# A transformer block on eight cores: the closing layernorm of a token block moved behind the next block's attention loop

**Profiler page.** One profiled execution on the slowest core, in us unless ns is written; L12 is line 12 of the kernel. 1 busy time (PEld: TensorE's weight loads), 2 busy tenths in 40 slices (PEclk: granted clock), 3 DMA queues, 4 the chain that ended last, 5 costly groups with the idle time before them and its releaser, 6 DMA issues.

```text
span 8488.9 us, 86084 instructions; the slowest of 8 cores (8440.5 to 8488.9 us)
## 1 busy us (share of the span) xinstructions
PE 4744.4 (56%) x24896; PEld 2642.4 (31%) x24896; DVE 3448.8 (41%) x6804; ACT 2762.2 (33%) x4129; POOL 1386.5 (16%) x1172
## 2 busy tenths in 40 slices
PE   0065555555656655555556555555565655555555
PEld 0033333333333333333323333333333433333332
DVE  1222444444432444444442244444443244444444
ACT  0022333333332333333332233333333233333333
POOL 1000122222210111111120022221121011221111
PEclk9976777777777777777777677777777766777777
DMA  5500111111121111111120011111112011111111
GB/s 171 186 21 35 51 52 55 53 50 52 50 72 40 43 53 50 50 53 50 51 76 25 35 50 50 50 50 51 52 53 75 16 65 50 50 53 55 53 50 45
DMA packets 124030, 475.62 MB, mean 56 GB/s; under 512 B 14742, under 2 KB 14999, under 8 KB 119467
## 3 DMA queue, kind: packets, MB, share of 16 engines
q1 hardware_dynamic: 104876, 386.22, 14.3%
q0 software_dynamic: 18688, 83.90, 2.8%
HBM read 419.72 MB, written 50.33 MB: 55 GB/s over the span
## 4 chain that ended last, share of the span: by engine, by line
DVE 32%; PE 26%; ACT 24%; issue 10%; DMA 4%; DVEq 2%; POOL 1%; ACTq 1%; SPq 0%; POOLq 0%
DVE poolF L929 6%; ACT poolF L230 4%; ACT poolF L924 3%; ACT poolF L919 3%; DVE poolF L933 3%; DVE poolF L937 3%; DVE poolF L217 2%; ACT poolF L941 2%; ACT poolF L945 2%; DVE poolF L810 2%; PE psT L261 2%; DVE poolF L952 2%; DMA poolF<-w_d 2%; PE psA L432 2%; PE psB L432 2%
## 5 line engine op out<-in xcount | busy, mean ns | idle before, releaser
L261 PE MATMUL psT<-idb,poolB 128*128 128x128 bf16 x1536 | 194.4, 307 | 1686.9 <-ACT poolB L780 588.8
L948 POOL TENSOR_TENSOR poolF<-poolF 128x512 f32<-128x512 f32 x512 | 650.2, 1270 | 2710.4 <-ACT poolF L945 2106.9
L929 DVE TENSOR_SCALAR poolF<-poolF 128x512 f32<-128x512 f32 x512 | 547.2, 1069 | 1239.0 <-ACT poolF L924 1239.0
L941 ACT ACTIVATE poolF<-poolF,cb 128x512 f32<-128x512 f32 x512 | 418.2, 817 | 1247.8 <-DVE poolF L937 1247.4
L261 PEld LDWEIGHTS psT<-idb,poolB 128*128 128x128 bf16 x1536 | 150.0, 139 | 1744.6 <-issue 1744.6
L598 PE MATMUL psG<-lnf,wa 128*128 128x256 bf16 x2048 | 355.6, 332 | 566.4 <-ACT poolB L604 560.4
L956 POOL TENSOR_TENSOR poolF<-poolF 128x512 f32<-128x512 f32 x512 | 656.9, 1283 | 74.3 <-POOL poolF L948 1.3
L830 PE MATMUL psA<-w2b,poolB 128*128 128x512 bf16 x1024 | 465.4, 454 | 220.5 <-DVE poolB L815 219.6
L908 PE MATMUL psF<-lnf,w1sb 128*128 128x256 bf16 x3584 | 484.4, 294 | 16.6 <-ACT poolF L924 16.6
L830 PE MATMUL psB<-w2b,poolB 128*128 128x512 bf16 x1024 | 466.7, 456 | 0.0
L830 PE MATMUL psC<-w2b,poolB 128*128 128x512 bf16 x1024 | 460.9, 450 | 0.0
(11 more groups left out here) (177 smaller groups left out, 8092.0 us busy)
## 6 DMA issues: line engine op xcount, KB each, us to landing
w2b<-wsc SPq DMA_DIRECT2D x512, 512.0 KB, 3.5
yout<-poolF SPq DMA_DIRECT2D x64, 512.0 KB, 2.7
xbuf<-xin SPq DMA_DIRECT2D x48, 512.0 KB, 4.0
xbuf<-xin POOLq DMA_DIRECT2D x48, 512.0 KB, 4.9
poolF<-w_d SPq DMA_DIRECT2D x16, 512.0 KB
poolF<-w_d POOLq DMA_DIRECT2D x16, 512.0 KB, 6.8
poolF<-w_d SPq DMA_DIRECT2D x8, 1024.0 KB
poolF<-w_d POOLq DMA_DIRECT2D x8, 1024.0 KB, 7.0
```

Source lines behind the costliest of these rows:

```text
L261: ttok = p.emit("T", lambda tt, src_slot=src_slot, dc=dc: tt.transpose(psT[:, dc * 128:(dc + 1) * 128], in_=poolB[:, src_slot + dc * 128:s ...
L929: xi4t = p.emit("V", lambda v, SL_A=SL_A, SL_B=SL_B: v.tensor_scalar(out=pf(SL_B, 512), in0=pf(SL_A, 512), scalar1=4.0, scalar2=4.0 * M1, ...
L941: y0t = p.emit("S", lambda s_, SL_E=SL_E, SL_D=SL_D: s_.activation(out=pf(SL_E, 512), in_=pf(SL_D, 512), func=AF.Gelu, scale=cb[:, CB_1:CB ...
L948: dtk = p.emit("G", lambda g_, SL_A=SL_A, SL_F=SL_F, SL_E=SL_E: g_.tensor_tensor(out=pf(SL_A, 512), in0=pf(SL_F, 512), in1=pf(SL_E, 512), ...
```

**Starting point.**

- time, median of 3 runs: 8498.95 us (8486.24 to 8511.23)
- the profiled execution: 8490.5 us, slowest core's span 8488.9 us
- cores: 8440.5 to 8488.9 us, granted TensorE clock 0.737 to 0.742 of full speed
- TensorE (PE) busy: 4744.4 us, 56%
- VectorE (DVE) busy: 3448.8 us, 41%
- ScalarE (ACT) busy: 2762.2 us, 33%
- GpSimd (POOL) busy: 1386.5 us, 16%
- chain that ended last: DVE 32%, PE 26%, ACT 24%, issue 10%, DMA 4%

**Computes.**

```python
def attn(x):
    Q, K, V = (heads(W, b) for W, b in ((Wq, bq), (Wk, bk), (Wv, bv)))
    Qf = relu(Q * norm @ P.T) + 1e-06
    Kf = relu(K * norm @ P.T) + 1e-06
    KV = einsum('bhnf,bhnd->bhfd', Kf, V)
    Ksum = Kf.sum(axis=2)
    denom = einsum('bhnf,bhf->bhn', Qf, Ksum) + EPS
    out = einsum('bhnf,bhfd->bhnd', Qf, KV) / denom[..., None]
    return out.transpose(0, 2, 1, 3).reshape(B, N, D_MODEL) @ Wo.T + bo

def ffn(x):
    h = pwlin_gelu(float2fix(x @ w1 + b1))
    return float2fix(h @ w2 + b2)

x = x + layernorm(attn(layernorm(x)))
x = x + layernorm(ffn(layernorm(x)))
```

**Change tried.**

`emit_final` is cut in two. Its first part (bias product, rounding of both halves into `XI2`) stays ahead of the attention loop; the rest (statistics, normalisation, sum, store) becomes a function `rest`, called behind the attention loop in the order of emission and ahead of the output projection. The store of half 1 is issued by GpSimd instead of SyncE. At the end of a sequence both parts are called one after the other. `emit_prologue`, which normalised and transposed the next block's input at step 3 of the FFN loop, is cut into `emit_prologue_norm`, called at step 1, and `emit_prologue_tr`, called at step 3. The load of that input is emitted just ahead of the loop, where it came first in step 0.

```diff
--- before.py
+++ after.py
@@ -344,7 +344,8 @@
         pending_final = None
         for b in range(min(BCORE, DBG_NSEQ) if DBG_PHASE >= 2 else 0):
             if pending_final is not None:
-                fin_seq = pending_final()
+                fin_seq, _frest = pending_final()
+                _frest()
                 pending_final = None
             else:
                 fin_seq = []
@@ -568,8 +569,7 @@
                 txb = p.tok("YX2")
                 return txa, txb
 
-            def emit_prologue(g8, txa, txb):
-                lnf_done = []
+            def emit_prologue_norm(g8, txa, txb):
                 pbg = list(state["psT_guard"])
                 ln1_ntoks = []
                 for t in range(2):
@@ -582,8 +582,14 @@
                         scale=lnstats[:, kidx:kidx + 1]),
                         waits=[txa if t == 0 else txb, kv_ready] + pbg, inc=True)
                     ln1_ntoks.append(ntok)
-                    lnf_done = transpose_tile(slotB, 0, 256, t, ntok)
-                return ln1_ntoks, lnf_done
+                return ln1_ntoks
+
+            def emit_prologue_tr(ln1_ntoks):
+                lnf_done = []
+                for t in range(2):
+                    slotB = LN1TM + t * 1024
+                    lnf_done = transpose_tile(slotB, 0, 256, t, ln1_ntoks[t])
+                return lnf_done
 
             def make_att(lnfd, rd_prev):
                 st = {"qev": {}, "qf_ev": {}, "rd_tok": None, "dt": None}
@@ -684,7 +690,8 @@
                     pre_prologue = None
                 else:
                     txa, txb = emit_prologue_x(g8)
-                    ln1_ntoks, lnf_done = emit_prologue(g8, txa, txb)
+                    ln1_ntoks = emit_prologue_norm(g8, txa, txb)
+                    lnf_done = emit_prologue_tr(ln1_ntoks)
 
                 if att_pre is not None:
                     att = att_pre
@@ -700,8 +707,9 @@
                 qf_ev = att["qf_ev"]
                 rd_tok = att["rd_tok"]
 
+                fin_rest = None
                 if pending_final is not None:
-                    fin_prev = pending_final()
+                    fin_prev, fin_rest = pending_final()
                     pending_final = None
 
                 a_ev = {}
@@ -730,6 +738,9 @@
                         out=poolB[:, AFM + gH * 256:AFM + (gH + 1) * 256],
                         in0=bankA[:, 0:256], in1=pf(rslot, 256), op=ALU.mult),
                         waits=[at, rc], inc=True)
+
+                if fin_rest is not None:
+                    fin_rest()
 
                 ffn_guard = []
                 fg_s = {}
@@ -842,6 +853,10 @@
                     return pd
 
                 px_next = None
+                pro_norm_next = None
+                if g8 + 1 < GB:
+                    prev_xbuf_toks = x2_toks + ln1_ntoks
+                    px_next = emit_prologue_x(g8 + 1)
 
                 def att_late(it):
                     if g8 + 1 >= GB:
@@ -858,13 +873,13 @@
                         att_stage_fns[3]()
 
                 for it in range(20):
-                    if it == 0 and g8 + 1 < GB:
-                        prev_xbuf_toks = x2_toks + ln1_ntoks
-                        px_next = emit_prologue_x(g8 + 1)
+                    if g8 + 1 < GB and it == 1:
+                        pro_norm_next = emit_prologue_norm(g8 + 1, *px_next)
                     if g8 + 1 < GB and it == 3:
-                        pre_prologue = emit_prologue(g8 + 1, *px_next)
+                        lnfd_next = emit_prologue_tr(pro_norm_next)
+                        pre_prologue = (pro_norm_next, lnfd_next)
                         att_n, q_s, qf_s, den_s, rden_s, rex_s = make_att(
-                            pre_prologue[1], att["rd_tok"])
+                            lnfd_next, att["rd_tok"])
                         att_stage_fns = (q_s, qf_s, den_s, rden_s, rex_s)
                     if it >= 4:
                         po_done = emit_po(it - 4)
@@ -964,7 +979,7 @@
 
                 def emit_final(po_done=po_done, g8=g8, b=b):
                     fin_toks = []
-
+                    xt2s = {}
                     bt = None
                     for s2 in range(2):
                         for half in range(2):
@@ -990,30 +1005,38 @@
                             out=xi2ap, in0=xi2ap, scalar1=M1, scalar2=None,
                             op0=ALU.subtract), inc=True)
                         fin_toks.append(xt2)
-                        _, rtok = ln_stats([xi2ap], cb[:, CB_EPS4:CB_EPS4 + 1], stat(S_R), stat(S_NMR),
-                                           wait_first=[xt2])
-                        n4 = p.emit("S", lambda s_, xi2ap=xi2ap: s_.activation(
-                            out=pf(LNT, 1024), in_=xi2ap, func=AF.Identity,
-                            scale=stat(S_R), bias=stat(S_NMR)),
-                            waits=[rtok] + list(state["sqs_guard"]), inc=True)
-                        outap = xi2ap
-                        ot = p.emit("V", lambda v, s2=s2, outap=outap: v.tensor_tensor(
-                            out=outap, in0=pf(LNT, 1024),
-                            in1=x2b[:, s2 * 1024:(s2 + 1) * 1024], op=ALU.add),
-                            waits=[n4], inc=True)
-                        tok0 = g8 * 256 + s2 * 128
-                        store_tok[s2] = p.emit(
-                            "Y", lambda y, b=b, tok0=tok0, outap=outap: y.dma_start(
-                                out=yout[b, tok0:tok0 + 128, :], in_=outap),
-                            waits=[ot], inc="S%d" % s2)
-                    return fin_toks
+                        xt2s[s2] = xt2
+
+                    def rest():
+                        for s2 in (1, 0):
+                            xi2ap = poolF[:, XI2 + s2 * 1024:XI2 + (s2 + 1) * 1024]
+                            _, rtok = ln_stats([xi2ap], cb[:, CB_EPS4:CB_EPS4 + 1],
+                                               stat(S_R), stat(S_NMR),
+                                               wait_first=[xt2s[s2]])
+                            n4 = p.emit("S", lambda s_, xi2ap=xi2ap: s_.activation(
+                                out=pf(LNT, 1024), in_=xi2ap, func=AF.Identity,
+                                scale=stat(S_R), bias=stat(S_NMR)),
+                                waits=[rtok] + list(state["sqs_guard"]), inc=True)
+                            outap = xi2ap
+                            ot = p.emit("V", lambda v, s2=s2, outap=outap: v.tensor_tensor(
+                                out=outap, in0=pf(LNT, 1024),
+                                in1=x2b[:, s2 * 1024:(s2 + 1) * 1024], op=ALU.add),
+                                waits=[n4], inc=True)
+                            tok0 = g8 * 256 + s2 * 128
+                            eng = "Y" if s2 == 0 else "G"
+                            store_tok[s2] = p.emit(
+                                eng, lambda h, b=b, tok0=tok0, outap=outap: h.dma_start(
+                                    out=yout[b, tok0:tok0 + 128, :], in_=outap),
+                                waits=[ot], inc="S%d" % s2)
+                    return fin_toks, rest
                 pending_final = emit_final
                 prev_xbuf_toks = x2_toks + ln1_ntoks
                 prev_h_ev = [h_ev.get(14), h_ev.get(15)]
 
 
         if pending_final is not None:
-            pending_final()
+            _ft, _frest = pending_final()
+            _frest()
             pending_final = None
 
         f0, f1 = p.count["S0"], p.count["S1"]
```

**Outcome.** New time over old: 0.9649, so faster.

| | before | after |
|---|---|---|
| time, median of 8 runs | 8497.51 us (8486.24 to 8523.58) | 8202.37 us (8185.59 to 8217.69) |
| ratio | | 0.9649, 95% interval 0.9634 to 0.9664 |
| the profiled execution | 8490.5 us | 8237.38 us, cores 8166.0 to 8235.8 us |

What follows compares the result with a forecast made beforehand. No engine is full; the 28 block boundaries are a serial walk over VectorE, ScalarE and TensorE. Taking 10.2 us off each, 286 us, from 8499 us gives 8213 us, 8 times in 10 between 8130 and 8290.

Steps and rivals of the forecast that it cites:

- The path was serial at the boundary, and the moved work would fit under the projection: At 28 block boundaries, one serial walk over VectorE, ScalarE and TensorE; the projection, about 10.2 us, runs under 16.5 us moved.
- the shorter of the two: At each boundary, the gain is the lesser of moved work (16.5 us) and projection (10.2 us): 286 us over 28.
- The scratch shared by all layernorms and VectorE's fixed order would push the projection's layernorm back by all that is saved: At each boundary, saving lost and early normalisations cost 2.6 us: 8572 us; chance of a slower kernel 0.03.
- The earlier normalisation is neutral: Two ScalarE normalisations put ahead of pair 1: 2.6 us taken, about as much given back; 1 us a boundary allowed either way.
- The attention loop might run at a higher granted clock: In the attention loop, less TensorE idle time before it may raise the clock and take off some more; no size given.

**Why the prediction was right.**

The main cause of the measured outcome: at 28 block boundaries VectorE used to stand idle for about 10 us while TensorE ran the attention output projection, and it now does the previous block's closing layernorm in that time. VectorE's wait for the projection fell from 326.1 to 35.9 us, the boundary from 40.04 to 29.62 us, and 28 x 10.42 = 292 of the 295 us are there. The forecast was 8213 us, 286 us off, with a range of 8130 to 8290 us; measured were 8202.37 us. The cause is shown by two runs. With the order of the full change, but the projection made to wait for the moved layernorm, the kernel took 8474.83 us, 0.9987 of the kernel before, and the wait was back at 309.3 us. With the cut of the closing layernorm alone, and the next block's normalisation left where it was, it took 8190.49 us, 0.9654 of the kernel before, as good as the full change (0.9649).

- **The path was serial at the boundary, and the moved work would fit under the projection: right.** The prediction took 16.5 us as moved and 10.2 us as the projection's time, and the shorter one as the gain: 286 us. The moved work measured 16.0 us and the gain 10.42 us a boundary. The forecast fell 9 us short because its 10.2 us is a mean over 32 blocks: the four first blocks of a sequence have no such boundary and waited for 7.9 us each, the 28 boundaries for 10.5 us, which makes 294 us. With only half 0's layernorm moved, 7.4 us and so shorter than the projection, the kernel took 8281.63 us, 205 us less than before, where 28 x 7.4 gives 207 us; the boundary was 7.8 us shorter. So both sides of "the shorter of the two" are measured, and a gain in proportion to the moved work (46% of 295 us) is not what came.
- **The scratch shared by all layernorms and VectorE's fixed order would push the projection's layernorm back by all that is saved: wrong, as judged.** It was the strongest case for a slower kernel, at 8572 us with 2.6 us for the early normalisations at each boundary. The projection's layernorm does wait for the moved work, but the projection itself does not; its first half had been done for 8 us when VectorE came to it (1590.5 us against 1598.5 us in the boundary shown). In this boundary VectorE took up nothing out of turn. The Trainium skill says the same in "PSUM — Partial Sum Buffer", section "Engine vs sequencer instructions": the queues of ScalarE, VectorE and GpSimd are strictly first in, first out. The trace agrees, with the first sum over the projection at 1598.50 us, 0.1 us behind the last operation of the moved layernorm.
- **The earlier normalisation is neutral: right as far as the runs can tell.** Alone it gave 0.9995 of the kernel before, interval 0.9982 to 1.0009. The stretch from pair 0 to pair 3 became 0.4 us shorter with it alone (25.12 to 24.67 us), which would be about 13 us over 28 blocks and is not resolved in the time; with the layernorm's cut alone and the normalisation left at step 3 the stretch was 24.90 us, so half of that came without it. It brings little because the wait changed its owner: in the full change ScalarE pays the 2.57 us ahead of pair 1, and TensorE waits 3.24 us for ScalarE's normalisation and 12.31 us for VectorE's copy of the transposes, in place of 16.21 us for the normalisation.
- **The attention loop might run at a higher granted clock: wrong, but without weight.** TensorE was at a granted clock of 0.50, its lower level of 1.2 GHz, in the loop at all 28 boundaries before and after, and the loop took the same 10.8 us, though TensorE stood idle for 18.08 us behind the loop's first products in the boundary shown before and for 1.61 us after. The products behind that gap, before and then after:

```profile
1598.57 1.19 PE L661 MATMUL psE<-poolF,shrow 16*128 16x256 f32 x2 [18.08 <-DVE poolB L729]
```

```profile
1572.58 1.19 PE L667 MATMUL psE<-poolF,shrow 16*128 16x256 f32 x2 [1.61 <-DVE poolB L737]
```

Two stretches of the kernel before, the loop and then the projection's first half; columns are length, busy time of each engine (instructions), granted clock, DMA share and rate:

```profile
core 7: us, PE busy (x) PEld busy (x) DVE busy (x) ACT busy (x) POOL busy (x), PEclk, DMA share, GB/s
...
1597.40:1608.40 11.00, 8.88 (x18) 3.61 (x18) 5.10 (x12) 1.12 (x3) 0.00 (x0) 0.50 0.12 48
1608.40:1618.60 10.20, 10.16 (x22) 2.98 (x23) 0.01 (x1) 0.00 (x0) 0.00 (x0) 0.58 0.00 0
```

And of the kernel after, the loop and then the moved layernorm with the whole projection beside it:

```profile
core 4: us, PE busy (x) PEld busy (x) DVE busy (x) ACT busy (x) POOL busy (x), PEclk, DMA share, GB/s
1571.40:1582.40 11.00, 8.88 (x18) 3.60 (x18) 5.10 (x12) 1.12 (x3) 0.00 (x0) 0.50 0.00 1
1582.40:1598.40 16.00, 15.03 (x40) 4.67 (x40) 6.51 (x14) 6.83 (x9) 0.60 (x1) 0.76 0.08 33
```

What did get shorter is the projection: over the 28 boundaries its first half took a mean of 8.15 us, 10.19 us before. That saves nothing, since in each of them it ends before the layernorm that hides it: VectorE's wait is 0 at all 28. The two rows of the projection also show the gain at a glance: 10.20 us with VectorE busy for 0.01 us, against 16.00 us in which both engines work.

The store of half 1 issued by GpSimd in place of SyncE was not tried apart. It is in the run in which the projection waits for the moved layernorm, and that run is at most 0.26% faster than the kernel before (8474.83 us, interval of the ratio 0.9974 to 1.0000), so the store doesn't carry the gain.

**What to carry to other kernels.**

Where one engine stands idle for another, look for work in its own queue, just ahead of the trigger of that wait, that the trigger doesn't need; emit only what frees the buffers (here the rounding out of PSUM, 4.7 us) ahead of the trigger and the rest behind it. The gain here was the shorter of the moved work and the wait, and both could be read from the profile before anything was built; the wait is to be taken over the places where the change acts (10.5 us at the boundaries, not the 10.2 us of all blocks). An operation moved earlier in a queue without gaps only moved its cost (2.57 us ahead of pair 1 here), and the engine that had waited for it found the next item of another queue in its way (12.31 us for VectorE's copy).

**What had not been expected of the hardware.**

The store moved to GpSimd's queue landed a median of 3.0 us after issue, against 2.6 us for the one left on SyncE's; the reason is not shown. Nothing in the kernel reads the stored block, and the buffer is written again only by the next block's rounding, over 150 us later.

TensorE's busy time says little of this change. The page of the kernel after shows 4884.0 us, on core 4 at a mean granted clock of 0.708, against 4744.4 us at 0.738 before. But on core 2 of the same execution, at 0.735, it is 4731.4 us, and with the cut of the closing layernorm alone, on a core at 0.755, it is 4634.4 us. So it goes with the clock that the core was granted. The lower clock left the boundary as it was, 29.62 us on core 4 and on core 0 (at 0.738), because TensorE isn't waited for there; elsewhere it came with a longer time: outside the sequences' blocks core 4 took 2730.0 us and core 0 took 2692.7 us.
